# Four-stage transformer kernel: rows first in both causal layers, waits per set of transfers, one meeting less, keys stored ahead of the queries' reload

**Profile.** How to read it: one execution, slowest core, us unless ns; L and a number is a source line. 1 busy time by engine, 2 the same in 40 slices (tenths; PEclk the granted TensorE clock), 3 DMA queues, 4 the chain that set the end, 5 groups by cost and what they waited for, 6 DMA issues and landing times.

```text
span 4238.6 us, 57105 instructions
## 1 busy us (share of the span) xinstructions
PE 3488.5 (82%) x21603; PEld 1679.5 (40%) x21604; DVE 2386.4 (56%) x3494; ACT 2099.9 (50%) x4557; POOL 886.0 (21%) x686
## 2 busy tenths in 40 slices
PE   4899999758898989898898877663498888889895
PEld 2445445323323333333333333332244434435574
DVE  3565656637474747474564544322567797785523
ACT  1566666436565656565565544331165545453221
POOL 1223422320101010101011011112333232110374
PEclk8999999979999999999999999776699989899897
DMA  4644445331313130303213143233343232203488
GB/s 126 190 144 136 134 124 174 96 104 33 82 27 83 27 86 24 90 21 85 65 45 79 29 108 99 70 90 101 104 115 109 74 100 78 66 23 121 117 201 224
DMA packets 332971, 403.27 MB, mean 95 GB/s; under 512 B 43994, under 2 KB 301386, under 8 KB 325773
## 3 DMA queue, kind: packets, MB, share of 16 engines
q1 hardware_dynamic: 280606, 344.53, 28.9%
q0 software_dynamic: 18432, 35.67, 3.6%
q10 hardware_dynamic: 33664, 19.53, 2.0%
HBM read 233.12 MB, written 156.96 MB: 92 GB/s over the span
## 4 chain that ended last, share of the span: by engine, by line
PE 57%; DVE 19%; DMA 6%; issue 6%; ACT 4%; POOL 3%; ACTq 2%; SPq 2%; PEldq 0%; POOLq 0%; PEld 0%; DVEq 0%; another core or an unknown queue 0%
PE PSUM L773 14%; DVE M L1002 11%; PE PSUM L733 11%; PE PSUM L751 10%; PE PSUM L678 6%; PE PSUM L795 3%; PE PSUM L714 2%; PE PSUM L592 2%; ACTq L555 2%; DVE best L1348 2%; DVE XR L1351 2%; DMA qk_d<-PH 1%; ACT P L943 1%; PE PSUM L781 1%; POOL xg_d L1392 1%
## 5 line engine op out<-in xcount | busy, mean ns | idle before, releaser
L1002 DVE TENSOR_REDUCE M<-PSUM 128x1 f32<-128x896 f32 (+7 forms) x1704 | 1704.0, 1032 | 1103.5 <-PE PSUM L733 669.5
L943 ACT ACTIVATE P<-PSUM 128x512 f32<-128x512 f32 (+2 forms) x3520 | 1580.7, 503 | 841.8 <-PE PSUM L751 510.9
L751 PE MATMUL PSUM<-QS,KS 101*128 101x512 bf16 (+2 forms) x3520 | 1080.8, 345 | 101.9 <-ACT P L943 57.3
L733 PE MATMUL PSUM<-KS,QS 99*128 99x512 bf16 (+3 forms) x3600 | 943.7, 345 | 255.1 <-issue 100.6
L773 PE MATMUL PSUM<-P,VA 128*17 128x384 f32 (+3 forms) x7040 | 788.3, 524 | 6.6 <-ACT P L943 6.6
L751 PEld LDWEIGHTS PSUM<-QS,KS 101*128 101x128 bf16 x3520 | 332.2, 99 | 845.3 <-ACT P L943 452.4
L644 POOL TENSOR_TENSOR QF<-QF,PH 128x1024 f32<-128x1024 f32 (+4 forms) x98 | 157.5, 1607 | 2040.2 <-ACT PH L898 2001.0
L733 PEld LDWEIGHTS PSUM<-KS,QS 99*128 99x128 bf16 x3600 | 319.1, 100 | 667.2 <-DVE M L1002 284.0
L678 PE MATMUL PSUM<-XT,W 128*128 128x512 f32 (+2 forms) x672 | 305.0, 582 | 8.5 <-DMA bq<-in_L_ffn_bk 4.3
L773 PEld LDWEIGHTS PSUM<-P,VA 128*17 128x17 f32 x7040 | 137.1, 97 | 248.7 <-issue 207.2
L736 PE MATMUL PSUM<-identb,maskB 128*128 128x128 bf16 x1024 | 217.8, 227 | 0.0
(11 more groups left out here) (199 smaller groups left out, 3070.2 us busy)
## 6 DMA issues: line engine op xcount, KB each, us to landing
qk_d<-PH SPq DMA_DIRECT2D x120, 256.0 KB
xg_d<-GX SPq DMA_DIRECT2D x19, 1152.0 KB, 11.5
yg_d<-GX SPq DMA_DIRECT2D x17, 1152.0 KB, 9.1
XF<-xg_d SPq DMA_DIRECT2D x18, 1024.0 KB, 7.7
VA<-n_L_ffn_expert_gate_up_w SPq DMA_DIRECT2D x64, 256.0 KB, 3.5
QS<-qk_d SPq DMA_DIRECT2D x36, 384.0 KB, 6.2
KS<-qk_d SPq DMA_DIRECT2D x36, 384.0 KB, 5.6
qk_d<-PH SPq DMA_DIRECT2D x48, 224.0 KB
```

Of the source, the lines that this page charges most:

```text
L733: mm = e.matmul(slot_heads(s, hb)[:, x, a:b], QS[0:KA, g, h + x, 128 * qt:128 * qt + 128], KS[0:KA, g, h + x, a:b], start=True, stop=not d ...
L751: mm = e.matmul(s[:, 0:q1 - q0], KS[0:KB, g, j, 128 * kt:128 * kt + 128], QS[0:KB, g, j, q0:q1], start=True, stop=not diag, skip_group_che ...
L943: e.activation(P[:, m % NP, 0:q1 - q0], s[:, 0:q1 - q0], ACT.Exp, scale=ly.scale).then_inc(S["act_p"], 1)
L1002: e.tensor_reduce(m[:, qt, h:h + hb], v[:, :, 0:kn], AX.X, ALU.max).then_inc(S["dve_a"], 1)
```

**Timings so far.**

| What | Value |
| --- | --- |
| three timed runs | 4247.9, 4249.04, 4254.94 us; median 4249.04 |
| the profiled execution | 4240.4 us, its span from first to last instruction 4238.6 us |
| TensorE busy | 3488.5 us, 82% of the span |
| VectorE busy | 2386.4 us, 56% |
| ScalarE busy | 2099.9 us, 50% |
| mean granted TensorE clock | 0.91 of full speed |
| start of `l0`: first statistics on DVE | 28.69 us |
| `l0`, the unit loop and `l1` begin at about | 23, 886 and 2942 us |

**Reference program.**

```python
    x = L0_attn_x
    x = x + _L0_attn_ref(_layernorm(x, axis=-1), ...)   # 16 heads, ALiBi slopes, causal
    x = x + _L0_ffn_ref(_layernorm(x, axis=-1), ...)    # 4 experts, each a full attention over its tokens
    x = x + _L1_attn_ref(_layernorm(x, axis=-1), ...)   # 16 heads, rotary positions, causal
    x = x + _L1_ffn_ref(_layernorm(x, axis=-1), ...)    # 64 experts, top 8, and a shared expert
    return x
```

**Modification.** The diff, cut to its core:

```diff
@@ causal_order
-        else:
+            if b == 0:
+                ev += [(t(-0.99), ("w1", 0)), (t(-0.98), ("w2", 0))]
+        elif b > 0:
             ev.append((t(-0.9), ("ld", b)))
         for k in range(NT):
-            ev.append((t(0.1 + 0.03 * k), ("bs", b, k)))
+            ev.append((t(-0.74 + 0.1 * k if l1 and b == 0 else 0.1 + 0.03 * k), ("bs", b, k)))
...
-                    ev.append((t(max(y + 0.42 + 0.2 * (g % 2), 1.07 + g)), ("ql", b, w, g)))
+                    back = 3.92 if g2 and not l1 else 0.0
+                    behind = 0.0 if b or g2 else 0.28 if g else 0.13
+                    ev.append((t(max(y + 0.42 + 0.2 * (g % 2), 1.07 + g, back) + behind), ("ql", b, w, g)))
@@ attention_pe, s1
+                    if l0:
+                        w.carried("first_rest", FIRST_REST)
+                    elif l1:
+                        w.wait_ge("w1_rest", "w2", 0)
@@ attention_pool, gx
-                    else:
-                        w.wait_ge("dve_x", "x2", i - 1, t + 6)
+                    elif i > 0:
+                        w.wait_ge("dve_x", "x2", i - 1, t + 6)
+                    else:
+                        w.carried("ahead_y", 16)
@@ attention_sp
+                elif kind == "w1":
+                    w.carried("ahead_wv", 16)
+                    for k, nm in enumerate(("w1_q", "w1_k", "w1_v")):
+                        e.dma_start(W[:, k, :, :], kn_weights(d[nm])).then_inc(S["w1_qkv"], 16)
+                elif kind == "w2":
...
@@ setup_sp
-            n = 0
...
-            e.wait_ge(S["setup"], n)
+            for h in range(2):
+                e.dma_start(XF[:, 4 * h:4 * h + 4, :], tokens(d["L0_attn_x"], 0)[:, 4 * h:4 * h + 4, :]).then_inc(
+                    S["first_rows"], 16)
+            e.dma_start(ident[:, :], d["c_ident"]).then_inc(S["first_ident"], 16)
...
@@ the program of SP
             setup_sp(e)
             barrier(e, "sp")
+            rest_sp(e)
             attention_sp(e, l0, {"nu": 0, "nex": 0, "block": 2})
             unit_loop(e, "sp", lambda O, v: attention_sp(e, O, v))
-            before_l1_sp(e)
-            barrier(e, "sp")
             attention_sp(e, l1, None)
```

More of the change, by code:

```diff
@@ L527, in build @@
         PO = PSUM[:, 7, :]
-        S = {k: ctx.enter_context(nc.semaphore(k)) for k in ENGINE_SEMS + DMA_SEMS + AHEAD_SEMS}
+        S = {k: ctx.enter_context(nc.semaphore(k)) for k in ENGINE_SEMS + DMA_SEMS + AHEAD_SEMS + FIRST_SEMS}
         L = {k: ctx.enter_context(nc.semaphore(k)) for k in LAST_SEMS}
@@ L702, in attention_pe @@
                         w.wait_ge("next_in", "nx", i)
+                    elif l0:
+                        w.carried("first_qk", 64)
+                    elif l1:
+                        w.wait_ge("w1_qkv", "w1", 0)
                     w.wait_ge("act_a", "xt", i, c, 1)
@@ L1102, in attention_dve @@
                         w.wait_ge("dve_x", "x2", i, t)
+                    elif i == 0:
+                        w.carried("first_rows", 32)
                     else:
@@ L1412, in attention_sp @@
                             S["x_in"], 16)
+                elif kind == "w1":
[3 more added lines that the diff above has]
+                elif kind == "w2":
+                    for k in range(2):
+                        w.carried(f"ahead_ld{k}", 48)
+                        w.carried(f"ahead_st{k}", 48)
+                    e.dma_start(COS[:, :], d["c_cos"]).then_inc(S["w1_rest"], 16)
+                    e.dma_start(SIN[:, :], d["c_sin"]).then_inc(S["w1_rest"], 16)
+                    e.dma_start(KS[96:99, :, :, :].rearrange("p g h n -> p (g h n)"), d["c_zero"]).then_inc(
+                        S["w1_rest"], 16)
+                    e.dma_start(W[:, 3, :, :], kn_weights(d["w1_o"])).then_inc(S["w1_rest"], 16)
+                    e.dma_start(rw[:, :, :], kn_weights(d["L1_ffn_gate_w"])).then_inc(S["w1_rest"], 16)
                 elif kind == "s2x":
@@ L1588, in setup_sp @@
         def setup_sp(e):
-            n = 0
-            for dst, name in ((ident, "c_ident"), (ones, "c_ones"), (upper, "c_upper"), (identb, "c_identb"),
-                              (maskB, "c_maskB"), (pid, "c_pid"), (tokid, "c_tokid")):
-                e.dma_start(dst[:, :], d[name]).then_inc(S["setup"], 16)
-                n += 16
-            for dst, name in ((e4, "c_e4"), (eoff, "c_eoff")):
-                e.dma_start(dst[:, :, :], d[name].rearrange("p (t e) -> p t e", t=NT)).then_inc(S["setup"], 16)
-                n += 16
+            for h in range(2):
+                e.dma_start(XF[:, 4 * h:4 * h + 4, :], tokens(d["L0_attn_x"], 0)[:, 4 * h:4 * h + 4, :]).then_inc(
+                    S["first_rows"], 16)
@@ L1597, in setup_sp @@
+            e.dma_start(ident[:, :], d["c_ident"]).then_inc(S["first_ident"], 16)
             ba = d["L0_attn_b_attn"]
-            for k in range(3):
+            for k in range(2):
                 e.dma_start(W[:, k, :, :], kn_weights(d["L0_attn_w_attn"][:, 256 * k:256 * k + 256])).then_inc(
-                    S["setup"], 16)
+                    S["first_qk"], 16)
             for k in range(2):
                 e.dma_start(bq[:, k, :], ba[256 * k:256 * k + 256].rearrange("(g p) -> p g", p=128),
-                            allow_slow_non_contiguous=True).then_inc(S["setup"], 16)
@@ L1604, in setup_sp @@
-            e.dma_start(W[:, 3, :, :], kn_weights(d["L0_attn_w_proj"])).then_inc(S["setup"], 16)
+                            allow_slow_non_contiguous=True).then_inc(S["first_qk"], 16)
+            e.dma_start(W[:, 2, :, :], kn_weights(d["L0_attn_w_attn"][:, 512:768])).then_inc(S["first_vo"], 16)
+            e.dma_start(W[:, 3, :, :], kn_weights(d["L0_attn_w_proj"])).then_inc(S["first_vo"], 16)
             e.dma_start(BVC[:, :], ba[512:768].rearrange("(g p) -> p g", p=128),
-                        allow_slow_non_contiguous=True).then_inc(S["setup"], 16)
@@ L1628, in setup_dve @@
             e.memset(nfl[:, :], 0.0)
[L1629 removed]
             e.memset(keyf[:, :], 0.0)
[L1631 to L1645 removed]
+            e.memset(VA[:, :, :, :, :].rearrange("p a t h d -> p (a t h d)"), 1.0)
         class Last:
```

65 lines of the change are left out of this document (31 added, 34 removed), and 2 rows, old and new, of the table ONE_BANK.

**Outcome.** Faster: a run takes 1.1% less time than it did.

The changed kernel took 4199.58 us in the median of four runs (4192.44 to 4206.99), before 4248.47 on the same chip (four runs, 4247.22 to 4254.94): a ratio of 0.989, 95% interval 0.986 to 0.992. The forecast was 4196.0, with a range of 4186 to 4213. Beside later experiments the same kernel gave 0.991 (0.989 to 0.992) and 0.986 (0.984 to 0.988) on other chips. So the two profiles are 33.4 us apart and the medians 48.9, and for that reason the traces are compared stretch by stretch.

The account below looks back on a forecast made before the run. TensorE holds 57% of the chain of waits; the change wins only in the 6% of DMA. 21.5 + 3.8 + 5.0 + 7.6 + 11.3 + 3.8 = 53.0 off 4249.04 gives 4196.0 us, range 4186 to 4213.

Parts of the forecast that it names:

- Start of `l0`: Beginning of layer 0: rows are SP's first issue, so the statistics start at 7.2 instead of 28.69, 21.5 us less.
- rival of rows that land late: Start of layer 0: rows land behind their own followers, winning 17.1, with DMA-bound middle too; 4214.5 us, chance 0.03.
- Keys' store: First keys of each layer: store issued ahead of the queries' reload, 3.8 us in `l0` and 3.8 us in `l1`.
- Row of maxima: Layer 0, batch 0: the row is issued 4.9 earlier, no longer behind the keys' reload; 5.0 us, at most 6.6.
- Batches 2 and 3: Layer 0, later rows of maxima issued in time: 3.8 us for each batch, 7.6 us together, 3.4 from below.
- Start of `l1`: Beginning of layer 1 without second loads and meeting: 12.85 - 2.4 + 0.85 = 11.3 us; bounds 4.5 and 13.7.
- the price of the loads beside them: Start of `l1`: two gather rounds fall into the loads at 1.2 us more each, -2.4; all four rounds would be 8.4.
- Gathers longer than 4.9: Sign of being wrong, start of `l1`: a gather landing above 4.9 us, the most seen before (median 2.8).
- Rival 2: Gathers of `l1` starve beside the loads: its start gives 4.5 instead of 11.3 us, total 4202.8; chance 0.13.
- 25 to 29 us: Sign of being right, start of `l1`: the time from first gather to normalising in the changed profile.
- Rival 1: DMA engines bound the middle, so moving issues does not move landings: 38.9 us won, total 4210.1; chance 0.12.
- Rival 3: Tighter TensorE work gets a lower clock: gain gone at 2.2% lower, 4293 us at 4%; chance 0.02.

Follow-up runs that it names:

- the start of `l1` alone: Before, with only layer 1's start changed: no meeting ahead of it, its weights and constants queued behind the rows' indices; 4236.81 us, ratio 0.999.
- the order alone: Before, with only the due times of the reloads changed, in both layers; 4227.17 us, ratio 0.996.

**Why the prediction was right, point by point.**

**Start of `l0`**: 21.5 forecast, 21.6 measured, and the same in every kernel with this part. The rival of rows that land late is out: they were there before the meeting had ended.

**Keys' store**: in `l0` 3.8 forecast, 3.1 measured in the first profile, 3.8 and 4.5 in the other two. The step held as written: reload 4.67 behind the queries' (4.7), share 0.53 with two stores. In the first profile the mixing was under-sized: the keys' reload, now beside the queries', took 7.9 from issue to first `s1`, where it was 6.2, so it gave back 1.8 and not 0.7. In `l1` the 3.8 was too high. Behind normalising the first `s1` came 3.9, 3.4 and 3.0 earlier in the three profiles, but 1.6 of that is there without the new order too, in the kernel with the start of `l1` alone; with the order alone it was 2.6, and 0.6 some exponentials into the second pass. I counted the gain at the first `s1` and did not ask what DVE's maxima, which are next in the chain, do with it.

**Row of maxima**: 5.0 forecast in batch 0, 5.1 measured in the first profile (8.2 with the keys' store, which is 3.1 of it), 5.2 and 6.8 in the other two. That 5.0 and 5.1 agree is partly luck. The issue behind the copy won the 4.9 forecast. But the reader follows the issue by 3.6 (81.58 to 85.18), where it was 4.9 in before (110.07 to 114.97, chain of waits below): leaving the transfer at nearly its old length missed 1.3.

```profile
110.76 4.07 DMA QS<-MR
...
114.97 0.58 PE PSUM L751
```

And the way from the first `s1` to the copy took 1.1 longer (31.66 instead of 30.57), a term that the forecast did not have. In the third profile, where that way was as short as in before, the whole is 6.8, above the 6.6 named as its upper end. Batches 2 and 3: 7.6 forecast, 8.7 measured. Batch 2's stall of 3.84 vanished to 0.1 us, by the period; so did the clock of 0.50 behind it.

**Start of `l1`**: 11.3 forecast, 8.0 measured (2922.50 to 2973.59 was 51.1, 2895.50 to 2938.59 is 43.1). The first step held: the gathers went out 13.8 earlier against 12.85 (the rows go out 0.5 sooner behind the loop's last store, and the first gather follows them by 0.20 instead of 0.72). The step that failed is the price of the loads beside them, -2.4: I took two rounds at 1.2 from the landings of the earlier trace rows. By gather to store, 32.0 against 25.3, it was -6.7, near the -8.4 that I named as the far bound. The gathers of before had never met 2.2 MB on another queue, and their longest landing of 4.9 said nothing of it; in the changed kernel the 16 gathers of batch 0 landed like this:

```profile
DMA to landing us min/median/max: 2.7/3.6/7.4
```

"Gathers longer than 4.9" stood among the signs of being wrong, and it came true. Rival 2's mechanism is what happened, at 6.7 of its 8.4; the start still gave 8.0 and not its 4.5 because the first gather came 1.0 earlier than forecast and the store's end won 0.9. With a chance of 0.13 I had it too low. That the store is late next held to the row: normalising waits 3.12 for it. The sign "25 to 29 us" from first gather to normalising was a slip: the forecast's own terms give 30.58 + 2.4 - 0.85 = 32.1, and 36.4 was measured.

**Rival 1** (DMA bound in the middle) is out: the column of batches 2 and 3 gives more than forecast. **Rival 3**, the lower clock, has no sign in the touched stretches of `l0`; in the loop the profiles of the changed kernel do have 31 to 41 us more at the lower level, but the clocks of the timed runs have it no lower than before's, and 3 us at most are missing there.

**The Trainium skill**, page "DMA: Bandwidth & Descriptors", section "Why a DMA increments its semaphore by 16 and not by 1": its rule, 8 engines for a store of 8 heads, agrees with 0.53 for two stores and with 0.98 once the store has 128 rows. Sixteen half-busy engines, which the single number of before also allowed, are excluded by the count of packets under way: mostly 8 in the one case, mostly 16 in the other. That it is the same 8 engines each time no trace here shows by itself; the second store landing 4.67 behind the first agrees with it.

The median is 3.6 us above the forecast. In the mean of the three profiles the touched stretches gave 50.6 of the 53.0: 2 us more in `l0`, 4.4 less in `l1`. That the total came so near is thus in part luck, as the loads' price and the excess in `l0` have opposite signs. Another 3 us are missing from the timed medians, within what these can tell.

**What to carry to other kernels.**

Price a gain at the next wait of the chain, not at the instruction that comes forward first. When loads are moved from ahead of latency-bound gathers to beside them, ask for the landing under that load, which no row of before shows; put behind the last urgent store what is not wanted before it. When a mean share of the DMA engines looks low, ask for the stretch in which the late transfers were under way. And take a second profile of the unchanged kernel before explaining a stretch that the change does not touch.

**What the hardware did that I had not expected.**

- Gathers on the software queue starved beside loads on the hardware queue: from gather to store 32.0 us with the loads beside it, 25.7 without. The mean share of the DMA engines over that stretch is only 0.60 (below, of the changed kernel), but this hides 1.01 to 1.25 while the loads ran (2904 to 2916) and at most 0.45 from 2918 on. What is lost beside the loads isn't made up behind them, since the next gathers wait for a buffer.

```profile
2902.00:2934.00 32.00, 0.00 (x0) 0.00 (x0) 10.54 (x23) 0.00 (x0) 15.36 (x16) 0.50 0.60 169
```

- With the same bytes, a store to 128 rows moved 377 GB/s at a share of 0.98, a store to 8 heads 186 at 0.53, and a reload in 16 partitions and rows of 2 KB 123 at 1.02: the busy share says little of the rate.
- At the first unit the same load landed so that PE waited either 1 us or 3.4 to 5.9, and behind the long wait the matmuls ran at a granted clock of 0.50 to 0.54; between the two profiles of before that made about 5.5 us at this place, of which 1.8 us were left at the loop's end.
- Executions of one program differ in how long TensorE stands at 1.2 GHz: 358 and 365 us of the unit loop in two profiles of before, 396 to 406 in three of the changed kernel.
